# Order of transposes back and one-hot products on TensorE in the segment-max pass of a graph kernel

## What was changed

TensorE's order within a batch becomes forward, backward, pick for the next batch. ScalarE's order of copies follows: the store of a batch comes ahead of the cast of the next batch's picks. Nothing else is changed.

```diff
@@ picked_pass, TensorE
                     for s in range(2):
                         pe.wait_ge(pick_evac, ready(n * 2 + s))
                         forward(5, n * 2 + (b0 + s), s, n * landed(5) + landed(5))
+                        backward(5, n * 2 + (b0 + s), s)
                         if s == 0:
                             pick(n * 2 + 1, n, 1, par)
                         elif not final:
                             pick(n * 2 + 2, n + 1, 0, 1 - par)
-                        backward(5, n * 2 + (b0 + s), s)
@@ picked_turn, ScalarE
             def picked_turn(n, par, final):
+                store(5, n * 2 + NB * POS[5], 0, n)
                 take_picks(n * 2 + 1, 1)
-                store(5, n * 2 + NB * POS[5], 0, n)
+                store(5, n * 2 + (NB * POS[5] + 1), 1, n)
                 if not final:
                     take_picks(n * 2 + 2, 0)
-                store(5, n * 2 + (NB * POS[5] + 1), 1, n)
```

## The computation

```python
def _L2_gnn_ref(inputs, W, b, src, dst):
    msgs = inputs[src]                                            # 100000 x 64
    agg = jax.ops.segment_max(msgs, dst, num_segments=n)          # 3125 x 64
    agg = jnp.where(jnp.isneginf(agg), 0.0, agg)
    rst = inputs + agg
    return rst @ W.T + b
...
h = jnp.maximum(_layernorm(x, axis=-1), 0.0)
x = x + _L2_gnn_ref(h, L2_gnn_W, L2_gnn_b, src, dst)
```

## The kernel as it stood

| | before |
|---|---|
| time, median of 3 runs | 4728.14 us (4727.08 to 4729.7) |
| profiled execution | 4732.34 us, span 4730.5 us |
| PE busy | 3131.9 us (66%) |
| DVE busy | 3236.0 us (68%) |
| ACT busy | 1989.0 us (42%) |
| POOL busy | 3163.3 us (67%) |
| one-hot products (L736), PE busy | 428.5 us, x4900 |

### Its profile

The page is one execution under the profiler, slowest core; times in us unless marked ns, Lnnn a source line. Parts: engine busy times, 40 slices in busy tenths (PEclk is TensorE's granted clock), DMA queues, the critical chain, the costliest instruction groups (busy, mean ns, idle before and its releaser), DMA issues. The chain is left out here.

```text
span 4730.5 us, 69392 instructions
## 1 busy us (share of the span) xinstructions
PE 3131.9 (66%) x18007; PEld 2216.8 (47%) x18007; DVE 3236.0 (68%) x6059; ACT 1989.0 (42%) x2409; POOL 3163.3 (67%) x3124
## 2 busy tenths in 40 slices
PE   0076677666467666666467899999536676676672
PEld 0044444333334333343267788888425555555551
DVE  4377777777467777777754788878327777777776
ACT  0167777777457777777820111111103222322321
POOL 1477777777577777777600777777547777777774
PEclk9976666767666667766678999999658888888886
DMA  7144444444244444444300233333125555555552
GB/s 271 32 125 130 126 130 128 131 129 128 78 117 126 130 128 131 130 127 131 97 3 13 74 88 88 89 85 88 38 70 166 169 162 165 165 169 167 164 168 83
DMA packets 499554, 560.28 MB, mean 118 GB/s; under 512 B 251476, under 2 KB 346347, under 8 KB 497334
## 3 DMA queue, kind: packets, MB, share of 16 engines
q0 software_dynamic: 105712, 182.68, 16.2%
q10 hardware_dynamic: 120964, 231.70, 13.0%
q1 hardware_dynamic: 272834, 145.35, 11.6%
HBM read 290.96 MB, written 268.26 MB: 118 GB/s over the span
## 5 line engine op out<-in xcount | busy, mean ns | idle before, releaser
L659 POOL DMA_INDIRECT Rg<-table,idx x2156 | 2074.3, 962 | 985.4 <-issue 692.5
L1319 DVE TENSOR_TENSOR_SCAN Rg<-keep,Rg,PS 128x1024 f32<-128x1024 uint8 (+1 forms) x294 | 687.5, 2338 | 165.7 <-PE PS L722 154.3
L750 PE MATMUL PS<-ident,Rg 128*128 128x128 f32 (+1 forms) x2352 | 433.6, 340 | 421.4 <-DVE Rg L1319 421.4
L750 PEld LDWEIGHTS PS<-ident,Rg 128*128 128x128 f32 (+1 forms) x2352 | 360.7, 216 | 478.3 <-issue 478.3
L659 POOL DMA_INDIRECT Z<-table128a,idx x392 | 432.3, 1103 | 132.3 <-issue 117.1
L659 POOL DMA_INDIRECT Z<-table,idx x392 | 440.7, 1124 | 119.5 <-issue 109.4
L725 PE MATMUL PS<-ident,Rg 128*128 128x128 f32 (+1 forms) x2156 | 406.0, 338 | 150.3 <-DVE Rg L1337 97.3
L725 PEld LDWEIGHTS PS<-ident,Rg 128*128 128x128 f32 (+1 forms) x2156 | 303.8, 167 | 426.1 <-issue 421.9
L1337 DVE TENSOR_TENSOR Rg<-Rg,wq 128x1024 f32<-128x1024 f32 x196 | 240.2, 1225 | 349.8 <-DMA Rg<-table,idx 349.8
L736 PE MATMUL PS<-rows,Z 125*128 125x192 bf16 x4900 | 428.5, 249 | 35.1 <-DVE Z L1490 35.1
L736 PEld LDWEIGHTS PS<-rows,Z 125*128 125x128 bf16 x4900 | 405.4, 99 | 56.8 <-issue 55.8
(11 more groups left out here) (275 smaller groups left out, 5636.0 us busy)
## 6 DMA issues: line engine op xcount, KB each, us to landing
states<-Rg ACTq DMA_DIRECT2D x196, 512.0 KB
states<-Z ACTq DMA_DIRECT2D x98, 768.0 KB
keep<-keep_flags SPq DMA_DIRECT2D x294, 128.0 KB, 3.0
Rg<-table,idx POOLq DMA_INDIRECT x2156
w_at_starts<-rows SPq DMA_DIRECT2D x16, 1568.0 KB, 26.8
encoded_attr<-Rg ACTq DMA_DIRECT2D x98, 256.0 KB
states<-Rg ACTq DMA_DIRECT2D x98, 256.0 KB
Z<-w_at_starts SPq DMA_DIRECT2D x196, 128.0 KB
```

Of the source, the lines that this page charges most:

```text
L659: nc.gpsimd.indirect_dma_start(ring[:, s, to, 0:w], None, table, bass.IndirectOffsetOnAxis(idx[:, s, k:k + 1], 0)).then_inc(gathered[p][s] ...
L750: last = nc.tensor.transpose(u_slot(p, s)[:, k * w:(k + 1) * w], i, ident[0:w, 0:w])
L1319: v.tensor_tensor_scan(SC[0:w, s, :], keep[0:w, s, :], t_slot(p, s).rearrange("p b e -> p (b e)")[0:w, :], SC[0:w, 1 - s, BATCH - 1:BATCH] ...
```

## Measured

Slower: a run takes 9.9% more time than it did.

| | before | after |
|---|---|---|
| time, median | 4727.61 us (4725.99 to 4729.7) | 5199.07 us (5194.77 to 5199.6) |
| ratio | | 1.0995, 95% interval 1.0976 to 1.1014 |
| span of the profiled execution | 4730.5 us | 5197.0 us |

The account below looks back on a forecast made before the run. GpSimd's gathers and TensorE were taken as joint limits of the segment-max pass, with TensorE's round setting it after the change. Waits of 275 us and 30 us of lost clock led to 5030 us, range 4980 to 5110.

Parts of the forecast that it names:

- What bounds the pass: Segment-max pass, 7.6 us a batch: GpSimd's six gathers (7.5 us) and TensorE's round (7.12 us) share the limit.
- The scan is uncovered: Between forward and backward, TensorE waits for each scan: 0.11 + 2.34 + about 0.15 for release, 2.6 us a batch.
- The cast is uncovered: Between products and forward, TensorE waits for the 0.48 us cast of the picks with releases, about 0.7 us a batch.
- The sum of the waits: Segment-max round becomes 7.12 + 2.6 + 0.7 = 10.4 us, above GpSimd's 7.5; 98 x (10.4 - 7.6) = 275 us.
- The clock: Idle TensorE in the segment-max pass may lose clock: put at 0.3 us a batch, 30 us in all.

## Looking back

### Why the prediction missed the size

**The cause.** The change made the kernel 10% slower because TensorE, in place of running the 50 one-hot products of the next batch while VectorE scans this one, stands idle until the scan is done, in each of 98 batches (2.61 us), and then waits 0.80 us for the cast of the products; and this gap costs more than its length, since it also takes TensorE's clock from 2.4 to 1.2 GHz for part of every round. The pass grew from 744.7 to 1214.0 us. With the changed order kept and the scan wait filled with 28 useless products a batch, it took 1041.9 us at full clock. That splits the 469 us: 297 us are waits (1041.9 - 744.7), 172 us are clock (1214.0 - 1041.9). The first figure is sure to about 20 us only: on the chip of that run the kernel before was 20 us slower, and no trace shows where. The second stands firmer: on that same chip, with TensorE's order changed and ScalarE's left as it was, the pass took 1211.8 us, which gives 170 us. As the gap was filled with products and with nothing else, it is not shown whether the idle time alone takes the clock down or the whole stretch without products, which holds the transposes too.

**What bounds the pass: right.** The prediction read two near-equal limits, GpSimd's six gathers (7.5 us a batch) and TensorE's round (7.12 us), against 7.60 us measured. After the change GpSimd has idle stretches of over 4 us in a round and TensorE alone sets it.

**The scan is uncovered: right.** Forecast 2.6 us a batch, measured 2.61. With half of the products put back ahead of backward (the transposes of the scan's result), the wait was 0.44 us and the round 8.59 us.

**The cast is uncovered: right.** This was a second-order effect of the order: with backward gone from behind the products, forward (the transposes ahead of the scan) follows them at once and waits for ScalarE's cast of their result. Forecast 0.7 us, measured 0.80. With the wait moved behind the six chunks that do not need it, the wait was gone and the round fell by 0.99 us, of which about 0.2 us is forward's own saving from its new order.

**The sum of the waits: slightly low.** Forecast 275 us, measured 297. The round with waits at full clock is 10.63 us, not 10.4. The cast took 0.1 us more than its term. For the rest, the last matmul of forward and the last of the products each reached 0.07 to 0.08 us into the work that followed them before the change (the products took 4.30 us but backward started after 4.23); now a wait stands there, and that overlap is lost twice in a round.

**The clock: the step that failed.** The prediction allowed 0.3 us a batch, 30 us, for lost clock; it was 1.76 us a batch, 172 us, nearly six times that. That the gap can cost clock was right; the size had no row behind it. The prediction itself named a stretch of the last pass in the kernel before, with TensorE busy 14.7 of 20 us at a granted clock of 0.83, said that such a clock would cost over 1 us a batch, and then discounted it. The top of its range, 5110 us, left room for 1.1 us a batch and so ended below the measured 5199. Two other stretches of the kernel before had a lower clock still (window; its length, busy us of PE, PEld, DVE, ACT and POOL, then the granted clock):

```profile
620.00:640.00 20.00, 14.99 (x49) 9.07 (x49) 14.94 (x33) 14.80 (x17) 15.12 (x17) 0.59 0.45 130
...
2200.00:2300.00 100.00, 68.96 (x237) 38.70 (x236) 75.16 (x159) 73.70 (x79) 75.93 (x80) 0.74 0.44 131
```

So none of these three stretches spoke for the milder value. Taken at 0.83, the forecast would have been near 5200. This is an estimate: at 0.83 a third of the time is at 1.2 GHz (0.5 x 1/3 + 1 x 2/3), and if TensorE is busy in all of that third, half of it is lost, a sixth of the round. The 10.4 us forecast for the round with its waits become 12.5, and 4728 + 98 x (12.5 - 7.6) = 5208 us. Measured were 1.76 on top of 10.63. That the changed pass, with TensorE busy 109.1 of 150 us, came out at 0.82 to 0.83 like the stretch of the last pass is in part luck: at busy shares of 69 to 75% the three stretches run from 0.59 to 0.83, so such a match gives a size and no more.

**Where the lost clock lands.** It falls almost all on the products, which are most of TensorE's work and come within 1.1 us of its return from the scan wait: 50 of them took 5.95 and 7.00 us in two rounds, 4.30 us with the gap filled. Over the pass their busy time was 592.1 us with the change and 422.8 us with the gap filled, 169 of the 172 us.

**ScalarE's part of the change: nothing that shows.** With ScalarE's order of copies put back and TensorE's left changed, the pass took 1211.8 us as against 1214.0.

### What to carry to other kernels

An engine's program order is a choice of what hides what: independent work belongs between an instruction and the one that needs another engine's answer to it, here 4.2 us of products over a 2.34 us scan; half of them there was almost enough for that gap. When a reorder opens a gap on TensorE, add the gap, then ask which copy or cast was hidden by the work that moved away, and then price the clock from stretches of the same trace with as much idle time rather than from a guess, with a range that covers them all, as their clocks differ; here this last term was over a third of the loss. Useless work put into a gap is a sharp test for a clock loss: where the kernel gets faster by it (here the pass fell from 1214.0 to 1041.9 us), the gap cost more than its length.

### What the runs showed that was not expected

Not all gaps cost clock. With gaps of 0.44 and 0.80 us on average in each round the clock stayed at 1.00 (half of the products put back, TensorE busy 128.3 of 150 us), and with the scan wait filled also (135.2 of 150 us). With the scan wait of 2.6 us in each round it was 0.80 to 0.83, whether the 0.8 us gap was there (busy 109.1 of 150 us) or not (116.1 of 150 us). The two values do not go in the order of the idle time: without the 0.8 us gap TensorE was busy for more of the window and its clock was the lower one, 0.80 as against 0.82 to 0.83. In one round the clock fell about 2 us after TensorE had come back to work; in the next it was at 0.50 already when backward started. So the slow instructions need not be the ones next to the gap. Whether the length of a single gap or the share of idle time decides is not told apart by these runs, as the kernels with the long gap are also those with the most idle time. Nor do they tell idle time from time without products. In one round of the changed kernel, 6.2 us pass from the end of one group of products (2904.83) to the start of the next (2911.00), with 2.9 us of transposes in them; before the change it was 2.8 us (2710.41 to 2713.24), all of it transposes, and in the run with the gap filled the added products stand in the middle of that stretch. A gap filled with transposes alone would tell the two apart; no run has one.

Six fp32 transposes followed by six bf16 products took about 0.2 us less in forward than the same twelve matmuls in four alternating groups of three, in which each change from group to group shows 0.19 to 0.20 us of idle time on the weight load. The change of type is not shown to be the cause: in the kernel before the same 0.20 us stands between forward's last bf16 group and the one-hot products, which are bf16 too:

```profile
2706.11 4.07 PEld L736 LDWEIGHTS PS<-rows,Z 125*128 125x128 bf16 x50 [0.20 <-issue]
```
